# A relational graph layer: outer product on VectorE, turned and multiplied by all bases on TensorE

**Trace summary.** One profiled execution on the slowest core, in us unless ns is written; L12 is line 12 of the kernel. 1 busy time (PEld: TensorE's weight loads), 2 busy tenths in 40 slices (PEclk: granted clock), 3 DMA queues, 4 the chain that ended last, 5 costly groups with the idle time before them and its releaser, 6 DMA issues. The chain is left out here.

```text
span 4528.1 us, 38613 instructions
## 1 busy us (share of the span) xinstructions
PE 2333.2 (52%) x9656; PEld 1495.2 (33%) x9656; DVE 2980.9 (66%) x3975; ACT 956.0 (21%) x1485; POOL 3342.7 (74%) x3131
## 2 busy tenths in 40 slices
PE   6840167764788730000433332068873766766663
PEld 6730144443555520000433332023221443444431
DVE  9986477775888856666311111068884899999995
ACT  0002122221455521111000000045552111111110
POOL 7777777774777747776688888877773777777776
PEclk9975555555898975555655555589996878777776
DMA  1124444442444432222122222255552111111110
GB/s 31 14 66 150 113 95 101 101 98 60 150 160 157 161 112 70 68 68 67 15 6 6 6 6 6 5 171 177 174 176 70 30 27 31 30 28 29 30 30 8
DMA packets 353504, 328.33 MB, mean 73 GB/s; under 512 B 228075, under 2 KB 300342, under 8 KB 352076
## 3 DMA queue, kind: packets, MB, share of 16 engines
q1 hardware_dynamic: 84640, 230.35, 14.2%
q0 software_dynamic: 143616, 45.45, 11.4%
q10 hardware_dynamic: 125024, 50.06, 4.8%
HBM read 170.38 MB, written 156.58 MB: 72 GB/s over the span
## 5 line engine op out<-in xcount | busy, mean ns | idle before, releaser
L549 POOL DMA_INDIRECT ring<-x_table,pos x784 | 776.2, 990 | 351.4 <-issue 243.7
L1440 POOL DMA_INDIRECT sum_table<-e_add_rows,e_add_idx x392 | 612.6, 1563 | 119.7 <-issue 117.2
L2028 PE MATMUL g_pX<-w,g_h_T 128*128 128x512 f32 x784 | 445.7, 720 | 160.0 <-DVEq L1882 159.6
L1846 POOL DMA_INDIRECT out_x<-g_out_rows,end_index x392 | 413.4, 1055 | 127.3 <-issue 119.6
L549 POOL DMA_INDIRECT ring<-h_table,src x392 | 405.6, 1035 | 129.8 <-issue 123.8
L549 POOL DMA_INDIRECT ring<-g_table,pos x392 | 376.3, 960 | 166.6 <-issue 124.1
L549 POOL DMA_INDIRECT ring<-con_table,pos x372 | 382.3, 1028 | 144.7 <-issue 112.7
L348 POOL DMA_INDIRECT x_dst<-in_x,dst x392 | 372.6, 950 | 129.0 <-issue 129.0
L1746 PE MATMUL f_pH<-f_T,w2in 128*128 128x448 f32 x672 | 310.7, 603 | 217.9 <-DVE f_T L1613 217.9
L1495 PE MATMUL e_pS<-e_values,e_equal 128*128 128x18 f32 x784 | 168.2, 377 | 388.3 <-DVEq L1469 321.2
L168 ACT ACTIVATE norm_sq<-norm_xc 128x896 f32<-128x896 f32 x168 | 157.1, 949 | 851.2 <-DVE norm_xc L141 665.7
(11 more groups left out here) (349 smaller groups left out, 5064.4 us busy)
## 6 DMA issues: line engine op xcount, KB each, us to landing
f_sums<-sum_table ACTq DMA_DIRECT2D x126, 238.0 KB
sum_table<-c_zero SPq DMA_DIRECT2D x39, 715.0 KB
rows_near<-con_table SPq DMA_DIRECT2D x1536, 0.1 KB
g_table<-c_g SPq DMA_DIRECT2D x42, 448.0 KB, 2.7
rows_near<-con_table ACTq DMA_DIRECT2D x1024, 0.1 KB
h_table<-a_xp SPq DMA_DIRECT2D x28, 560.0 KB, 3.5
a_x<-in_x SPq DMA_DIRECT2D x28, 448.0 KB, 6.0
b_h_node<-h_table ACTq DMA_DIRECT2D x28, 448.0 KB, 5.1
```

The source lines that it names most:

```text
L549: pool.indirect_dma_start(out=ring[:, t, :], out_offset=None, in_=table, in_offset=bass.IndirectOffsetOnAxis(ap=idx[:, c * C + t:c * C + t ...
L1440: pool.indirect_dma_start(out=g.sums[b], out_offset=bass.IndirectOffsetOnAxis(ap=aidx[:, c % 2, t:t + 1], axis=0), in_=add[:, c % 2, t, :] ...
L1846: pool.indirect_dma_start(out=g.out, out_offset=bass.IndirectOffsetOnAxis(ap=g.endI[:, n:n + 1], axis=0), in_=out[:, c % 2, t, :], in_offs ...
L2028: last = nc.tensor.matmul(pX[d % 2][:, j * 512:(j + 1) * 512], tsb[:, 0, quad], g.w3[:, (2 * d + j) % 4, :], start=True, stop=True)
```

**Old kernel.**

| | before |
|---|---|
| median of 3 runs | 4533.46 us (4529.64 to 4534.53) |
| profiled execution, its span | 4529.86 us, 4528.1 us |
| TensorE busy | 2333.2 us (52%) |
| VectorE busy | 2980.9 us (66%) |
| ScalarE busy | 956.0 us (21%) |
| GpSimd busy | 3342.7 us (74%) |
| the stage of the change | about 3468 us to the end |
| gathers and scatters of GpSimd in it | 392 and 392, mean 0.995 and 1.055 us |
| old product on VectorE (two tiles, 1024 columns) | 196, mean 1219 ns |
| an addition of 224 columns in `finish` | 56, mean 565 ns |
| mean granted TensorE clock | 0.689 of full speed |

**Task.**

```python
x, y = h[src], h[dst]                          # h: normalised, rectified features
c = w_comp[etype]                              # 16 coefficients per edge
xb = jnp.einsum('ei,bio->ebo', x, weight)      # 16 bases of 32 x 32
msg = jnp.einsum('eb,ebo->eo', c, xb)
x_hat = x @ A1_w.T + A1_b
y_hat = y @ A2_w.T + A2_b + rel_emb[etype]
a = jnp.tanh(jax.nn.relu(jnp.sum(x_hat * y_hat, axis=-1) / scale))
nei = jax.ops.segment_sum(a[:, None] * msg, dst, num_segments=N)
curr = h[src[last_e]] @ self_loop_weight
h_new = jnp.where((in_deg > 0)[:, None], nei + curr, 0)
out = jax.nn.relu(h_new)                       # added to x
```

**Modification.** The sum over the bases moves behind the multiplication by the weights. VectorE forms per edge the outer product of its 16 coefficients, read from `pR` in PSUM, and its 32 features: 512 values (`outer`). TensorE turns these in four transposes per tile, ScalarE copies the 512 columns to SBUF (`outer_T`), and four accumulating matmuls with the bases stacked as 512 x 32 (`w3`) give the tile's 32 message values in `pM`. The reduction over bases on VectorE is gone. The self-loop term is added in `finish`, not in `messages`. The source features have two buffers, and `x_full` and the feature steps stand at other places of VectorE's order.

```diff
-        g.w3, g.w3x, g.w3y = sb("w3", [P, 4, NB * F]), sb("w3x", [P, 4, 2 * F]), sb("w3y", [P, 4, F + NB])
+        g.w3, g.w3x, g.w3y = sb("w3", [P, 4, F]), sb("w3x", [P, 4, 2 * F]), sb("w3y", [P, 4, F + NB])
...
-        for t in (g.w2in, g.w3, g.w3x, g.w3y):
+        for t in (g.w2in, g.w3x, g.w3y):
...
-            self.load(sp, g.w3[rows, j, :], g.weight)
+            self.load(sp, g.w3[:, j, :], g.weight[j * P:(j + 1) * P, :])
...
-            def pairs(c, ds):
+            def products(c, ds):
                 for d in ds:
-                    ts = slice(2 * d, 2 * d + 2)
-                    if d % 2 == 0:
-                        dve.wait_ge(rel_sb, c * Q + (d // 2 + 1))
-                    dve.wait_ge(bases_done, c * D + (d + 1))
-                    nc.vector.tensor_tensor(bases[:, d % 2], pX[d % 2][:].rearrange("p (t o b) -> p t o b", t=2, b=NB),
-                                            rel[:, c % 2, ts, RT - NB:RT].unsqueeze(2).to_broadcast([P, 2, F, NB]), ALU.mult)
-                    dve.drain().then_inc(bases_used, 1)
-                    nc.vector.tensor_reduce(swap(msg[:, :, ts]), bases[:, d % 2], AX.X, ALU.add)
+                    q, j = d // 2, 2 * (d % 2)
+                    if j == 0:
+                        dve.wait_ge(rel_sb, c * Q + (q + 1))
+                    if c * D + d > 1:
+                        dve.wait_ge(outer_turned, c * C + 2 * d - 2)
+                    share = pR[q % 2][:, 0:4 * RT].rearrange("p (t c) -> p t c", c=RT)[:, j:j + 2, RT - NB:RT]
+                    nc.vector.tensor_tensor(outer[:, d % 2],
+                                            h_src[:, c % 2, 2 * d:2 * d + 2, :].unsqueeze(2).to_broadcast([P, 2, NB, F]),
+                                            share.unsqueeze(3).to_broadcast([P, 2, NB, F]), ALU.mult).then_inc(outer_ready, 1)
...
-                nc.vector.tensor_copy(end, g.end[:, part(c)])
-                dve.drain()
-                nc.vector.tensor_tensor(rel[:, a, :, 0:F], rel[:, a, :, 0:F], bc_feat(end), ALU.mult)
                 if c + 1 < EC:
                     one_hot(c + 1, 0)
                 dve.wait_ge(squashed, c + 1)
-                nc.vector.tensor_copy(squash, att[:, 1, :])
-                dve.drain()
-                nc.vector.tensor_tensor(msg[:], msg[:], bc_tile(squash, F), ALU.mult)
-                dve.drain()
-                nc.vector.tensor_tensor(msg[:], msg[:], swap(rel[:, a, :, 0:F]), ALU.add)
+                dve.wait_ge(added, c * C + C)
+                dve.drain()
+                nc.vector.tensor_tensor(msg[:], swap(pM[:, 0:C * F].rearrange("p (t f) -> p t f", f=F)), bc_tile(att[:, 1, :], F),
+                                        ALU.mult)
...
+                    nc.vector.tensor_tensor(area, area, rel[:, a, ts, 0:F], ALU.add)
+                    dve.drain()
                     nc.vector.scalar_tensor_tensor(out=to, in0=area, scalar=0.0, in1=swap(g.by_feature(c))[:, ts], op0=ALU.max,
                                                    op1=ALU.add)
...
+            x_full(0)
+            ns = center(0)
             one_hot(0, 0)
-            one_hot(0, 1)
-            ns = center(0)
             for n in ns:
                 w.spread(dve, n)
-            for k in range(2):
-                w.finish(dve, ns[k], h[k][:]).then_inc(h_ready, 1)
+            finish_features(0, ns)
+            one_hot(0, 1)
             for c in range(EC):
                 more = c + 1 < EC
-                pairs(c, range(0, 2))
+                products(c, range(0, 2))
                 if c:
                     cr.chain(dve, c - 1, g.preall[0:F, c - 1, :])
-                pairs(c, range(2, 4))
+                products(c, range(2, 4))
                 if c:
                     finish(c - 1)
-                pairs(c, range(4, 8))
+                products(c, range(4, 6))
+                if more:
+                    x_full(c + 1)
+                products(c, range(6, 8))
                 if more:
                     ns = center(c + 1)
-                pairs(c, (8, 9))
+                products(c, range(8, 10))
                 if more:
                     w.spread(dve, ns[0])
                     w.spread(dve, ns[1])
-                pairs(c, (10, 11))
+                products(c, range(10, 12))
                 if more:
                     dve.wait_ge(turned, 2 * c + 2)
-                    for k in range(2):
-                        w.finish(dve, ns[k], h[k][:]).then_inc(h_ready, 1)
-                pairs(c, (12, 13))
+                    finish_features(c + 1, ns)
+                products(c, range(12, 14))
                 messages(c)
...
+            def keep(c, ts):
+                for t in ts:
+                    n = c * C + t
+                    act.wait_ge(outer_turned, n + 1)
+                    if n > 1:
+                        act.wait_ge(added, n - 1)
+                    nc.scalar.copy(outer_T[:, t % 2, :], pY[:, t % 2 * 512:(t % 2 + 1) * 512]).then_inc(outer_sb, 1)
...
+                for q in range(Q):
+                    keep(c, range(4 * q, 4 * q + 4))
+                    if q + 2 < Q:
+                        quad(c, q + 2)
+                    if more and q == 3:
+                        w.square(act)
+                        w.square(act)
+                    if more and q == 4:
+                        w.root(act)
+                        w.root(act)
+                act.wait_ge(scored, c + 1)
+                nc.scalar.activation(att[:, 1, :], att[:, 0, :], ACT.Tanh).then_inc(squashed, 1)
...
+                    pe.wait_ge(outer_ready, (n - 2) // Q * D + (n - 2) % Q * 2 + 2)
...
-                for d in (2 * q, 2 * q + 1):
-                    if c * D + d > 1:
-                        pe.wait_ge(bases_used, c * D + (d - 1))
-                    for j in range(2):
-                        last = nc.tensor.matmul(pX[d % 2][:, j * 512:(j + 1) * 512], tsb[:, 0, quad], g.w3[:, (2 * d + j) % 4, :],
-                                                start=True, stop=True)
-                    last.then_inc(bases_done, 1)
+
+            def turn_product(c, t):
+                pe.wait_ge(outer_ready, c * D + t // 2 + 1)
+                n = c * C + t
+                if n > 1:
+                    pe.wait_ge(outer_sb, n - 1)
+                if t < 2:
+                    pe.wait_ge(turned_sb, c * 2 + 2)
+                src = outer[:, t // 2 % 2, t % 2].rearrange("p b i -> p (b i)")
+                for k in range(4):
+                    last = nc.tensor.transpose(pY[:, t % 2 * 512 + k * P:t % 2 * 512 + (k + 1) * P], src[:, k * P:(k + 1) * P],
+                                               g.ident[:])
+                last.then_inc(outer_turned, 1)
+
+            def add_up(c, t):
+                pe.wait_ge(outer_sb, c * C + t + 1)
+                for k in range(4):
+                    last = nc.tensor.matmul(pM[:, t * F:(t + 1) * F], outer_T[:, t % 2, k * P:(k + 1) * P], g.w3[:, k, :],
+                                            start=(k == 0), stop=(k == 3))
+                last.then_inc(added, 1)
 
             for c in range(EC):
                 quads(c)
                 pe.wait_ge(hot_ready, 2 * c + 1)
                 pe.wait_ge(turned_sb, c * 2 + 2)
                 relation(c, 0)
+                relation(c, 1)
                 if c:
                     cr.turn(pe, c - 1, run[:, :, C - 1])
-                relation(c, 1)
-                if c:
-                    cr.turn_back(pe, c - 1)
-                for q in range(2, Q):
-                    if q == QE:
-                        pe.wait_ge(hot_ready, 2 * c + 2)
-                    relation(c, q)
+                for t in range(C):
+                    turn_product(c, t)
+                    if t:
+                        add_up(c, t - 1)
+                    if c and t == 3:
+                        cr.turn_back(pe, c - 1)
+                    if t % 4 == 3 and t // 4 + 2 < Q:
+                        if t // 4 + 2 == QE:
+                            pe.wait_ge(hot_ready, 2 * c + 2)
+                        relation(c, t // 4 + 2)
+                add_up(c, C - 1)
...
-        "L2_b2": L2_gnn_b2, "weight": np.transpose(np.asarray(L3_gnn_weight), (1, 2, 0)).reshape(F, NB * F), "w_comp": L3_gnn_w_comp, "slw": L3_gnn_self_loop_weight,
+        "L2_b2": L2_gnn_b2, "weight": np.asarray(L3_gnn_weight).reshape(NB * F, F), "w_comp": L3_gnn_w_comp, "slw": L3_gnn_self_loop_weight,
```

More of the change, by code:

```diff
@@ L1804, in stage_relations @@
         ring, xf = ring_of(g, F), sb("x_full", [P, C, F])
-        h = (sb("h_src", [P, C, F]), sb("h_dst", [P, C, F]))
+        h_src, h_dst = sb("h_src", [P, 2, C, F]), sb("h_dst", [P, C, F])
         etype = sb("etype", [NREL, C * P], i32)
@@ L1810, in stage_relations @@
         rel = sb("rel", [P, 2, C, RT])
-        bases = sb("bases", [P, 2, 2, F, NB])
+        outer, outer_T = sb("outer", [P, 2, 2, NB, F]), sb("outer_T", [P, 2, 512])
```

(73 more changed lines are left out.)

**Estimate beforehand.** GpSimd, at 72 us and more per chunk, was taken to stay the bound over TensorE's 61 to 66 us; a gain of 0 to 8 us, plus little, gave 4527 us, range 4514 to 4565 us.

**After the run.** The kernel now needs 9.3% more time.

| | before | after |
|---|---|---|
| median | 4533.99 us (4 runs) | 4955.36 us (4 runs, 4949.75 to 4959.81) |
| ratio | | 1.0928, 95% interval 1.0914 to 1.0942 |
| profiled execution, its span | 4529.86 us, 4528.1 us | 4958.48 us, 4956.8 us |

What follows compares the result with a forecast made beforehand.

Steps and rivals of the forecast that it cites:

- The forecast gain of 0 to 8 us: Relations stage: GpSimd's work stays unchanged, part of its 5.8 us wait for VectorE may stay; gain 0 to 8 us.
- four of 0.56 us: VectorE per chunk: four quarter additions of 0.56 us each, added by the change.
- a tile on TensorE at full clock at 1.36 to 1.46 us: TensorE per edge tile: four transposes, 0.46 us, and four f32 products in eight passes, 0.9 to 1.0 us.
- its price of a chunk: TensorE in the relations stage: 54 us plus 7 us of stalls, about 61 us; 66 us partly at low clock.
- The prediction's own way to the slower side: TensorE bounds the relations stage at clock 0.78: 76 us a chunk, 4620 us; chance of slower by over 0.2%: 0.23.
- the 54 us of work: TensorE per chunk at full clock: 28 tiles about 40 us, seven relation quads 12 us, feature transposes 2 us.
- the 7 us of stalls: TensorE per chunk: 7 us of stalls at the chunk boundary and behind the long VectorE pieces.

**Why the prediction was wrong.**

The main cause of the measured outcome: the new TensorE work ran at half clock throughout. The sum over the bases takes eight f32 passes per tile of 128 edges, and each moves only 32 columns; the granted clock stood at 0.50 for the whole stage of 1390 us while TensorE was busy 1340 us. A chunk of 28 tiles took 98 us, where VectorE's pace had been 69 us and GpSimd's 75 us. With the same passes widened to 128 columns, which only adds work, the clock of nearly every 100 us rose to between 0.84 and 1.00, the chunk fell to 59.8 us where TensorE set it, and the kernel took 4523.03 us instead of 4955.36 us. That one difference is worth 432 us, more than the whole loss of 421 us.

Point by point:

- The prediction said that GpSimd, with its 784 DMAs of 0.98 us and more and a gap of 0.3 us behind each, sets the end of the kernel before. Right: with the passes widened GpSimd waited for no engine, VectorE waited 82.4 us for gathered rows, and the kernel took 4523.03 us, 11 us less than before. The forecast gain of 0 to 8 us was slightly small. From the first gather to the last scatter that kernel needed 1034.6 us instead of 1048.9 us; 7.7 us of the difference are GpSimd's waits for VectorE and 6.4 us are shorter gathers (976 ns instead of 992 ns each), which the prediction didn't have.
- It said that VectorE loses about 18 us per chunk and that the new product costs what the old one did. Right: the reduction of 17.1 us is gone, the product measured 1220 ns against 1219, and VectorE was busy 2719.0 us instead of 2980.9 us in the whole kernel, 18.7 us less per chunk. The self-loop addition came in three parts of 0.43 to 0.50 us, not in four of 0.56 us, because the work area in its PSUM bank had become larger (352 columns instead of 292).
- It priced a tile on TensorE at full clock at 1.36 to 1.46 us and a chunk at 61 us. With 128 columns per pass, at full clock, they measured 1.33 us and 59.8 us; eight passes of 32 columns, where that run still had some, took 0.81 us at full clock instead of the 0.9 to 1.0 us priced. The price was about right, for a clock that this kernel didn't get.
- The step that failed is the clock in its price of a chunk, "about 61 us at full clock, 66 us with part at the low one". The prediction gave no reason for this clock, and the runs showed 0.50 from end to end and 98 us. The profile of the kernel before held a warning. In another of its stages TensorE was busy 73% of 350 us at clock 0.51 (length; busy us of PE, PEld, DVE, ACT, POOL; clock; DMA share; GB/s):

```profile
650.00:1000.00 350.00, 257.24 (x749) 157.65 (x750) 266.85 (x449) 75.05 (x108) 267.07 (x257) 0.51 0.47 101
```

- A busy TensorE is therefore no reason to expect the full clock. The runs on the new kernel say the same: with half of the 32-column passes left out TensorE was busy 93.25% at clock 0.52; with the operands exchanged, so that 128 columns move, it was busy 94.48% at 0.95.
- The prediction's own way to the slower side was right in kind, TensorE as the bound at a reduced clock, and wrong in size: it kept the mean clock of before, 0.78, and came to 76 us a chunk and 4620 us. That 0.78 was measured on work with passes of 512 columns that the change removes. With 0.50 its own sum, 54 / 0.50 + 7, gives 115 us; 98 us were measured, because the 54 us of work and the 7 us of stalls were priced too high. At full clock 28 tiles of 1.25 us (0.44 us of transposes, 0.81 us of passes), seven relation quads of 1.62 us (read in the run with widened passes) and the feature transposes come to about 48 us. Twice that with the 2.4 us per chunk that TensorE waited is close to the measured chunk.
- How 98 us a chunk become 421 us: fourteen chunks take 1371 us. Ahead of them lie 45 us from the first gather to TensorE's first work, and behind them 49 us, the finish of the last chunk and its 28 scatters. Together that is 1466 us from the first gather to the last scatter, where before GpSimd's DMAs and gaps filled 1048.9 us nearly without a break: 417 us more. The profiled execution grew by 428.7 us; the other 11.8 us lie ahead of the stage, and their cause stays open (in the other three runs on the new kernel the stage also began later than before, by 5 to 11 us).
- Another possible cause was the hand-over between TensorE, ScalarE and VectorE, which the prediction counted in its 7 us of stalls. It wasn't the cause: TensorE stood still 0.6 us in all before its 3136 passes of the sum. With half of them left out a tile took 1.60 us instead of 2.46 us on TensorE, 337 us in 392 tiles, and the kernel took 366 us less. The rest fits the stretches in which the clock rose there, and wasn't taken apart.

What stays open is the rule by which the chip grants the clock. In this kernel it is shown that wider passes release it. But with half of the narrow passes left out the clock rose for some stretches in the midst of passes of 32 columns, and in the 350 us of the kernel before shown above it stayed low although most passes moved 128 to 512 columns (the widest of them with a single row of weights). So the width of a pass alone doesn't decide.

The Trainium skill's page "TensorE: Matmul & The Clock Gate", in the section "What's actually happening", says that the gate is set by "how busy the PE has been recently". Read by the busy share of the profile, this trace disagrees: 97.84 us busy in 100 us at clock 0.50. The measurement decides. The Trainium skill's page "Trainium Kernel Development and Optimization", section "Performance Expectations", warns that matmul busy time is a bad measure of how near a kernel is to its peak, and names the busy share of the weight loads as a good one. The trace agrees with the first: in the same 20 us TensorE was busy 19.76 us at clock 0.50 and, with the widened passes, 20.00 us at 1.00. It disagrees with the second: the weight loads were busy 19.18 and 19.87 us there.

**What to carry to other kernels.**

When a change moves work to TensorE, ask not only how long its passes take but at which clock they will run, and look for a stretch of the profile with passes of the same shape in the same density; a mean clock of before belongs to the work that is being removed. Price the work at both levels: here the two prices of a chunk were 60 us and 98 us, one below and one above the 75 us that GpSimd needed (1048.9 us in 14 chunks). If a pass of 32 columns costs nearly what one of 128 costs (0.101 us against 0.111 us at full clock here), the narrow operand may be better as the stationary one: exchanging the operands brought the clock from 0.50 to 0.93 over the stage, though that kernel leaves out turning the result back, and what this would cost wasn't measured. Widening the narrow operand by copies of itself needed nothing more and took 4523.03 us. And look at the gaps of the engine that issues the DMAs: it was saturated at 77% busy, and took away the gain that the faster VectorE had offered.

**What was unexpected of the hardware.**

A TensorE busy 96% of the time stayed at its low clock for 1390 us without one rise. Adding columns to every pass (from 32 to 128) made each pass faster, because the clock rose: 0.196 us from start to start at clock 0.50 with 32 columns, 0.111 us at full clock with 128. At the same full clock a pass of 32 columns took 0.101 us, so 96 more columns cost 0.010 us.
